# Two sign convolutions: bands in one transfer, pair 0 in two, one image sum moved to VectorE

**Trace summary.** One profiled execution on the slowest core, in us unless ns is written; L12 is line 12 of the kernel. 1 busy time (PEld: TensorE's weight loads), 2 busy tenths in 40 slices (PEclk: granted clock), 3 DMA queues, 4 the chain that ended last, 5 costly groups with the idle time before them and its releaser, 6 DMA issues.

```text
span 185.0 us, 5413 instructions; the slowest of 8 cores (182.0 to 185.0 us)
## 1 busy us (share of the span) xinstructions
PE 169.3 (92%) x1643; PEld 153.8 (83%) x1643; DVE 164.6 (89%) x306; ACT 151.8 (82%) x293; POOL 108.3 (59%) x160
## 2 busy tenths in 40 slices
PE   6969697999999999999999999999999999999900
PEld 2348587999999999999999999999999999999700
DVE  6975687999999999999999999999999999999920
ACT  3725789999999999999999999999999999956200
POOL 3795743686666666666566666666666666661400
PEclk9996999999999999999999999999999999999995
DMA  5999999999999999999999999999999999998681
GB/s 137 241 252 253 253 282 253 282 254 243 329 323 288 359 333 278 356 317 251 357 347 329 336 322 301 290 306 360 340 340 312 344 397 363 355 334 304 226 268 47
DMA packets 9740, 54.85 MB, mean 296 GB/s; under 512 B 1619, under 2 KB 1622, under 8 KB 9714
## 3 DMA queue, kind: packets, MB, share of 16 engines
q1 hardware_dynamic: 9472, 54.13, 94.6%
q10 hardware_dynamic: 242, 0.41, 0.6%
HBM read 28.19 MB, written 26.31 MB: 295 GB/s over the span
## 4 chain that ended last, share of the span: by engine, by line
PE 80%; DMA 5%; issue 3%; ACT 3%; DVE 3%; SPq 1%; ACTq 0%; POOL 0%; DVEq 0%; POOLq 0%
PE slots L681 77%; PE slots L655 3%; DMA bands<-band_rows 2%; DMA band_rows<-rows 2%; ACT unread L455 1%; ACT unread L465 1%; DVE pairs L612 1%; DMA row_taps<-k 1%; DVE signs L605 1%; SPq L281 1%; DVE rows L266 0%; PE slots L641 0%; ACT compared L492 0%; DVE means L597 0%; DVE row_taps L545 0%
## 5 line engine op out<-in xcount | busy, mean ns | idle before, releaser
L681 PE MATMUL slots<-signs,bands 113*128 113x224 bf16 x1536 | 157.4, 260 | 3.7 <-DVE signs L605 2.3
L681 PEld LDWEIGHTS slots<-signs,bands 113*128 113x128 fp8e4 x1536 | 144.9, 99 | 12.0 <-issue 4.7
L605 DVE SCALAR_TENSOR_TENSOR signs<-slots,pairs 112x448 bf16<-112x448 f32 x128 | 79.3, 683 | 0.5 <-PE slots L655 0.4
L612 DVE TENSOR_TENSOR pairs<-pairs,slots 112x448 f32<-112x448 f32 x126 | 71.9, 616 | 0.0
L455 ACT ACTIVATE unread<-pairs 112x896 bf16<-112x896 f32 x61 | 57.3, 947 | 2.9 <-DMA pairs<-x 1.5
L465 ACT ACTIVATE unread<-slots 112x896 bf16<-112x896 f32 x60 | 54.4, 912 | 5.3 <-PE slots L681 4.7
L429 POOL TENSOR_SCALAR steep<-pairs,means 112x896 bf16<-112x896 f32 x30 | 30.3, 1011 | 33.4 <-DVE means L597 33.4
L492 ACT ACTIVATE compared<-pairs,means 112x896 bf16<-112x896 f32 x30 | 31.0, 1035 | 3.2 <-DVE means L597 3.2
L369 POOL TENSOR_SCALAR signs<-steep 112x896 bf16<-112x896 bf16 x30 | 28.4, 948 | 4.6 <-POOL steep L429 4.6
L369 POOL TENSOR_SCALAR signs<-compared 112x896 bf16<-112x896 bf16 x30 | 28.6, 952 | 0.0
L386 POOL TENSOR_TENSOR pair_sums<-pair_sums,conv_sums 112x2 f32<-112x2 f32 x30 | 5.8, 195 | 16.8 <-ACT unread L465 16.8
(11 more groups left out here) (41 smaller groups left out, 30.2 us busy)
## 6 DMA issues: line engine op xcount, KB each, us to landing
pairs<-x SPq DMA_DIRECT2D x32, 784.0 KB, 26.8
out<-pairs SPq DMA_DIRECT2D x30, 784.0 KB, 27.1
bands<-band_rows SPq DMA_DIRECT2D x12, 148.7 KB
out<-pairs SPq DMA_DIRECT2D x3, 392.0 KB, 5.2
band_rows<-rows SPq DMA_DIRECT2D x4, 152.2 KB
out<-pairs ACTq DMA_DIRECT2D x1, 392.0 KB, 7.5
bands<-band_rows SPq DMA_DIRECT2D x4, 74.6 KB
bands<-band_rows SPq DMA_DIRECT2D x4, 74.2 KB
```

The source lines that it names most:

```text
L605: nc.vector.scalar_tensor_tensor(sign_of(1, i, channels), slot_of(i)[:, channels, :], minus_mean1(i), item(i)[:, channels, :], ALU.subtrac ...
L612: nc.vector.tensor_tensor(where, where, taken, ALU.subtract).then_inc(added, 1)
L681: last = nc.tensor.matmul(slots[:, p % SLOTS, c, 0:PAIR * W], bands[:, g % BAND_RING, at:at + M], signs[layer][:, p % RING, c, :, dx:dx + ...
```

**Starting point.**

- time, median of 3 runs: 188.32 us (188.04 to 190.23)
- profiled execution: its own time: 186.91 us
- span of its slowest core (core 1): 185.0 us (cores: 182.0 to 185.0)
- busy: TensorE / VectorE / ScalarE / GpSimd: 169.3 / 164.6 / 151.8 / 108.3 us
- chain that ended last: PE 80%, DMA 5%, issue 3%, ACT 3%, DVE 3%
- transfers: 54.85 MB, 296 GB/s over the span

**Reference program.**

```python
def conv(x, kernel):      # depthwise 3x3, 'SAME', on signs of both
    xq = sign(x)          # x >= 0 -> 1, else -1
    kq = sign(kernel)
    return conv_general_dilated(xq, kq, (1, 1), 'SAME', feature_group_count=256)

def gn(v):                # groups of 8 channels, per image: over H, W and the 8 channels
    return (v - mean) / sqrt(var + 1e-5)

x = x + conv(gn(x), L0_conv_kernel)   # x: 16 x 112 x 112 x 256, float32
x = x + conv(gn(x), L1_conv_kernel)
```

**Change tried.** The rows of bands come in one transfer of 112 partitions, described as 4 blocks of 28; for this 31 copies of the row are stored in DRAM instead of 28. Pair 0 comes in two transfers of four channels each, and the store of the first rows is issued between them. ScalarE and VectorE wait for both halves before their first sum. TensorE waits for pair 1 and runs three more warm-up matmuls before the first convolution, and one less between the convolutions of pairs 0 and 1. The means of pair 0 are brought before the last part of pair 1's convolution instead of behind it. Image 9 is summed on VectorE instead of on ScalarE.

```diff
-COPIES = 28
+BLOCK, BLOCKS = 28, 4
+COPIES = BLOCK + BLOCKS - 1
-WARM_UP = (28, 3, 1)
+WARM_UP = (28, 3, 0)
+LANDED_WARM_UP = 3
-DVE_SUMMED = (1, 3, 5)
+DVE_SUMMED = (1, 3, 5, 9)
...
-        def load_bands(queue, g, first, end, signal, partitions=range(0, H, COPIES)):
-
-            for h in partitions:
-                src = bass.AP(band_rows.tensor, g * ROW_W + M + 1 - h + first,
-                              [[GROUPS * ROW_W - 1, COPIES], [1, end - first]])
-                queue.dma_start(bands[h:h + COPIES, g % BAND_RING, first:end].bitcast(BYTE), src).then_inc(signal, DMA)
+        def load_bands(queue, g, first, end, signal):
+
+            src = bass.AP(band_rows.tensor, g * ROW_W + M + 1 + first,
+                          [[GROUPS * ROW_W - BLOCK, BLOCKS], [GROUPS * ROW_W - 1, BLOCK], [1, end - first]])
+            queue.dma_start(bands[0:H, g % BAND_RING, first:end].bitcast(BYTE), src).then_inc(signal, DMA)
...
-            load(0)
+            sp.dma_start(pair(0)[:, 0:HALF, :, :], x[0, :, 0:HALF, :, :]).then_inc(upper_half_loaded, DMA)
             store_rows(sp, 0)
+            sp.dma_start(pair(0)[:, HALF:GROUP, :, :], x[0, :, HALF:GROUP, :, :]).then_inc(loaded[0], DMA)
             load(1)
...
+                if i == 0:
+                    act.wait_ge(upper_half_loaded, DMA)
...
+            dve.wait_ge(upper_half_loaded, DMA)
             sum_image(1)
...
                 for half in range(HALVES):
                     bit1(p, half)
+                if p == 1:
+                    sum_image(9)
                 for part in vector_parts(p):
                     add(p, part)
...
-                    if p == 0:
-                        pe.wait_ge(dve_sum_ready, len(DVE_SUMMED))
+                    if (p + SLOTS) * PAIR + 1 in DVE_SUMMED:
+                        pe.wait_ge(dve_sum_ready, DVE_SUMMED.index((p + SLOTS) * PAIR + 1) + 1)
...
             warm_up(WARM_UP[1])
+            pe.wait_ge(loaded[1], DMA)
+            warm_up(LANDED_WARM_UP)
             for part in range(len(PARTS)):
                 conv(0, 0, part)
...
             warm_up(WARM_UP[2])
             for part in range(len(PARTS)):
+                if part == len(PARTS) - 1:
+                    bring_means(0)
                 conv(0, 1, part)
-            bring_means(0)
```

More of the change, by code:

```diff
@@ L145, in sign_conv_kernel @@
         stored = [sem(f"stored{b}") for b in range(BUFFERS)]
+        upper_half_loaded = sem("upper_half_loaded")
         image_sum_ready = sem("image_sum_ready")
@@ L674, in conv @@
                     if layer == 1:
-                        pe.wait_ge(layer1_loaded, (H // COPIES + 1) * DMA)
+                        pe.wait_ge(layer1_loaded, 2 * DMA)
                 if layer == 0 and p % GROUP_PAIRS == 0 and part == 0:
-                    pe.wait_ge(bands_loaded[g], (H // COPIES + (LAYERS if g else 1)) * DMA)
+                    pe.wait_ge(bands_loaded[g], (1 + (LAYERS if g else 1)) * DMA)
                 for c in channels:
```

**Outcome.** Slower: a run takes 19.5% more time than it did.

The changed kernel took 225.37 us (median of 4 runs, 223.53 to 226.37) against 188.52 us for the kernel before: ratio 1.195, 95% interval 1.189 to 1.201. It is slower by 37 us where 2.7 us of gain was forecast.

The account below looks back on a forecast made before the run. TensorE was taken to bound the kernel from 31 us on. Gains of 1.9 us (earlier bands, full clock) and 0.8 us (sum of image 9) made 2.7 us, from 188.3 to 185.6 us, range 183.9 to 187.9.

Parts of the forecast that it names:

- evenly spread: Band read: one issue and evenly spread rows should also bring earlier the transfer that image 5's sum awaited until 17.18 us.
- the issues that were saved: Band read before the first convolution: one issue instead of four (1.71 us) starts the last row about 1.2 us earlier.
- the first 31 us: Start of the kernel: the change acts only here, and what it gains should reach the end.
- The split of pair 0: Loads at the start: store perhaps 0.4 us earlier, but transfer engines idle about a microsecond; pair 1 and bands queue behind.
- earlier bands: Before the first convolution: with full clock, they let the second pair's convolution start near 15.3 us instead of 17.2.
- way to slower: Start: pair 0's late half after 9 us, pair 1 after 13, hold TensorE; clock falls; 189.5 us; chance of slower 0.06.
- the first matmul: Start of the first convolution: estimated 0.8 us earlier, worth little alone as images 2 and 3's signs end near 15.2.
- The clock: TensorE, 13.8 to 17.2 us: three more warm-up matmuls shorten the idle gap; 18 matmuls took 3.36 us instead of about 1.85.
- The sum of image 9: Third pair's means: sum leaves ScalarE (0.94 us, 0.19 us read), VectorE gives back about 0.2; gain 0.8 us.
- The means of pair 0: Sums and means after the second pair's convolution start: 1.9 us earlier, from earlier bands plus full clock.

**Why the prediction was wrong.**

**The main cause, which the forecast did not have, is that the change's transfers are dealt to few of the 16 transfer engines.** The forecast took one band transfer of 112 rows for "evenly spread" and saw no difference between 28 and 31 copies of a row: it priced the issues that were saved, and put how a transfer is dealt to the engines at nothing. In the changed kernel a store of 31 rows kept a share of 0.06 to 0.07 of the engines busy, which is one of sixteen, and the band read, 4 blocks of 28 rows, 0.27, about four. The store took 9.52 us instead of 2.82, the first convolution started at 25.16 instead of 12.73 us, and the kernel took 1.195 times as long (225.37 against 188.52 us). With only 32 copies in place of 31 the ratio fell to 1.062; with only the four transfers of 28 rows put back, to 1.089; with both, to 1.014. With 32 copies and the one read of bands cut as 16 blocks of 7 instead of 4 of 28, which moves the same bands in the same number of transfers, it was 0.997.

The Trainium skill, "DMA: Bandwidth & Descriptors", section "Why a DMA increments its semaphore by 16 and not by 1", says that a transfer runs on the largest number of engines, up to 16, that divides the size of the slowest dimension on both sides; by that rule 31 rows get one engine, 4 blocks four, 28 rows fourteen, and 32 rows or 16 blocks all. The trace agrees: by the rises of their semaphores these transfers landed in 1, 4, 14 and 16 parts, and the shares of 0.07 and 0.27 fit the first two. The runs that changed these counts go the way of the rule.

**Why it cost the whole kernel, and not only the start.** The forecast let the change act only through the first 31 us, as TensorE bounds the kernel from there on. In the changed kernel the third pair's means came at 44.51 us instead of 31.23, so 13 of the 37 us were lost by then and 24 after. Every pair is dealt over all engines too (its semaphore rises sixteen times), so it has landed only when the slowest engine has moved its part. A load issued at 139.81 us had fifteen parts landed by 146.87 and the last at 166.48. An estimate of what the fullest engine carries, from the sizes of the transfers (64 loads and stores of 784 KB in 16 parts are 3136 KB; rows, taps and bands come on top, on one, four, 14 or 16 engines), stands beside how far the last part of a pair's load landed behind its eighth (median over the loads of the slowest core):

| kernel | fullest engine, KB (estimate) | against before | last part behind the eighth, us | measured ratio |
|---|---|---|---|---|
| before | 3354 | 1 | 2.5 | 1 |
| changed | 4475 | 1.33 | 16.3 | 1.195 |
| changed, bands by four transfers of 28 | 4050 | 1.21 | 12.9 | 1.089 |
| changed, 32 copies | 3779 | 1.13 | 9.6 | 1.062 |
| changed, 32 copies and bands by four transfers | 3354 | 1.00 | 3.2 | 1.014 |
| changed, 32 copies and 16 blocks | 3333 | 0.99 | 3.7 | 0.997 |

The time follows this load, at roughly half of its excess. Part of the reason may be in the rates, which no run separates: one engine alone moved 18 to 24 GB/s and four together 25 each, while in the kernel before each had 18.5 (296 GB/s over 16). The loss shows in three forms: the start, 12.4 us later; TensorE's idle time ahead of convolutions, 24.2 us instead of 3.7 (the longest wait 10.17 us, for a pair of which one part landed 13.9 us behind the other fifteen); and the matmuls' busy time, 166.7 instead of 157.4 us, as the clock fell behind such waits. Issuing was held up too: an issue of 2.6 KB behind a 4-block read of 594.9 KB took SyncE 9.31 us. That the full queue of the crowded engines was what it waited for is argued, not shown.

**The split of pair 0: mechanism seen, size missed.** The change loads pair 0 in two halves and stores the first rows between them. The forecast counted an idle microsecond of the transfer engines, netted it against earlier bands, and named the late half only as its way to slower, worth 189.5 us; it is not what made 225. With the transfers well spread but the split kept, pair 0 was there at 10.30 us, the first convolution started at 15.06 instead of 12.73, and the ratio was 0.997 (0.993 to 1.000). With pair 0 whole again, these were 8.63 and 13.98 us, and 0.977 (0.964 to 0.989). These are the slowest cores; the medians of the eight cores go the same way: first convolution at 13.1 us before, 14.5 with the split, 13.4 without, third pair's means at 31.3, 33.2 and 29.9 us. So the split ate the gain of the rest, and the first matmul, forecast 0.8 us earlier, was by either count earlier in no run. What the traces show of the reason: the second half is issued only behind the store, at 4.4 us, both sums of pair 0 wait for it, and pair 1 and the bands queue behind it.

**The clock.** The forecast saw the granted clock fall to 0.55 from 13.8 to 17.2 us, behind an idle stretch of 1.5 us, and let three more warm-up matmuls hold it. That fall was read on one core. From 15 to 18 us of the kernel before, the clock was below 1.00 on four of the eight cores (0.50 to 0.69) and at 1.00 on the others, so on half of the cores there was nothing to gain. In the changed kernel TensorE stood idle from 10.2 to 18.56 us on the slowest core, and the clock was at 0.50 from 16 to 25 us, which is 1.2 of 2.4 GHz; it fell on all eight cores. With spread transfers and the split it was at 0.50 from 15 to 18 us on five cores. With pair 0 whole it was below 1.00 on three (0.50 to 0.68): those where the first convolution waited 2.1 to 3.1 us for the bands and began at 14.20 us or later; on the other five it began by 13.98 us, behind idle stretches of at most 1.61 us. So three more matmuls were not enough where pair 0 or the bands came late, and in the changed kernel both did.

**The sum of image 9** was sized rightly: with pair 0 whole, the means of the second and of the third pair are 5.23 us apart, before 6.04, so 0.81 us against the 0.8 us forecast; on all eight cores the distance is 5.2 us, before 6.0 to 6.1. No run took this part out alone: that the sum of image 9 did it is read from the wait of 1.00 us ahead of the third pair's means, which is gone. The means of pair 0, brought earlier, came at 19.27 us, before at 19.63; 1.9 us was forecast, and the late first convolution (13.98 instead of 12.73) is the likely reason that the rest is missing.

**What stays open.** With pair 0 whole the timed gain is 1.1 to 3.6%. In the traces, one of each kernel, the median span of the eight cores is 2.1 us shorter than before, but that of the slowest core is not (185.2 against 185.0 us). Why this core, whose third pair's means came 1.2 us earlier than before, lost that again was not settled.

**What to carry to other kernels.**

Before one transfer replaces several, look at the first dimension of both sides as the instruction has it: a count like 31, or 4 blocks in front, left most transfer engines idle here, and one more row (32) together with a finer cut (16 blocks) brought the time from 225 back to 188 us. Where everything goes through the same engines, the fullest one sets the pace, so add up what each carries. And splitting a transfer to let a store pass moves the second half behind that store: whoever waits for both halves pays.

**What was not expected of the hardware.**

A one-engine transfer is visible in a share of transfer engines of 0.06 to 0.07 and a rate of 18 to 24 GB/s over microseconds; four engines gave 100 GB/s at 0.27. The number of parts in which a transfer lands can be counted in the rises of its semaphore: 1 for 31 rows, 14 for 28, 16 for 32. Two transfers that raise one semaphore are told apart by these rises, and not by the name that the profile gives to the wait. A crowded engine delays transfers that are dealt to all sixteen: the last part of a pair's load landed 16.3 us behind its eighth, before 2.5. A single issue of SyncE took at most 3.3 us in the kernel before and 4.1 us in the runs with spread transfers, but 8.1 to 9.3 us in the three runs with a crowded engine.
